# Router weights travel with the scattered rows, ACT weights the results on their way out of PSUM, and part of the shared expert joins x early

### What is the reference?

```python
h = _layernorm(x, axis=-1) * (1 + cb) + sb
x = x + gb * _L0_ffn_ref(h, ...)
# _L0_ffn_ref, for each token:
shared = down_s(silu(gate_s(h)) * up_s(h))           # an expert that every token uses
scores, indices = top_k(sigmoid(router(h)), 2)       # two of eight experts
scores = scores / sum(scores)
combined = sum over the two experts e: scores[e] * down_e(silu(gate_e(h)) * up_e(h))
return shared + combined
```

### Which lines change?

A row in `rows_dram` gets two more numbers (`ROW = D + 2 + TOP`), the two router weights, which ACT writes with a second small instruction beside the first expert. `wts` now holds one round only. In `y_rows` DVE picks the weight that belongs to the block's expert (two more `scalar_tensor_tensor` of 128x4, and an addition in `y_rows_out`), and ACT multiplies with it as it copies the down result out of PSUM: four activations of 128x128 with a scale for each partition, in place of one of 128x512. `copy_y_out` gets a wait for `y_rows_out` of the same block.

At the end of each turn of blocks DVE runs a new function, `add_shared`: shared results of one step times gb, added to `xs` (two `tensor_tensor` of 128x512). Nine of them stand in the turns and two behind the last block. `combine` adds the two expert results (128x512), adds the shared result for steps 11 to 15 only, and multiplies with gb, so POOL's `finish` keeps only the addition to `xs`. `y_in` becomes a ring of four, which takes over the places of `ew_in` and of `y_out`, and the shared expert's steps 11 to 13 all stand ahead of the first combine.

```diff
-ROW = D + 2
+ROW = D + 2 + TOP
-        y_in = pairs[:, 0:2048].rearrange("p (u n k d) -> p u n k d", u=2, n=ST, k=TOP)
+        y_in = pairs[:, 0:4096].rearrange("p (u n k d) -> p u n k d", u=RING, n=ST, k=TOP)
-            def load_y(j, u, k):
-                if not (isinstance(k, int) and k == 0):
-                    sp.wait_ge(s_comb, j - 1)
+            def load_y(j):
+                if j >= RING:
+                    sp.wait_ge(s_comb, j - RING + 1)
...
-            load_y(0, 0, 0)
-            load_y(1, 1, 0)
-            with sp.Fori(1, STEPS // 2) as k:
-                for u in range(2):
-                    load_y(k * 2 + u, u, k)
-                    store_out(k * 2 + u - 2)
+            for j in range(RING):
+                load_y(j)
+            for j in range(RING, STEPS):
+                load_y(j)
+                store_out(j - RING)
...
             def finish(j, u):
-                alone(s_comb, j + 1)
-                gate = gb_all[:, ds(j * (STEP // T), STEP // T), :]...
-                g.tensor_tensor(a4, a4, gate, ALU.mult).then_inc(s_gated, 1)
                 alone(s_gated, j + 1)
                 rows = xs[:, ds(j * ST, ST), :]
                 g.tensor_tensor(rows, rows, acc[:, u, :, :], ALU.add).then_inc(s_fin, 1)
...
-                a.activation(token_rows[:, :, D + 1], top_f[:, :, 0], ACT.Copy).then_inc(s_e0, 1)
+                a.activation(token_rows[:, :, D + 1], top_f[:, :, 0], ACT.Copy)
+                a.activation(token_rows[:, :, D + 2:ROW], wts[:, :, :], ACT.Copy).then_inc(s_e0, 1)
...
-                a.activation(y_out[:, u, :, :], DN[half][:, 0:BT * D]..., ACT.Copy).then_inc(s_yo, 1)
+                sc.wait_ge(s_id, v + 1)
+                for n in range(BT):
+                    last = a.activation(y_out[:, u, n, :], DN[half][:, n * D:(n + 1) * D], ACT.Copy, scale=y_wt[:, u, n:n + 1])
+                last.then_inc(s_yo, 1)
...
+                for t, same in ((0, ALU.is_equal), (1, ALU.not_equal)):
+                    v.scalar_tensor_tensor(y_part[:, u, t, :], erows[:, u, :, D + 1], block_e[:, ds(m, 1)],
+                                           erows[:, u, :, D + 2 + t], same, ALU.mult)
...
+                v.tensor_tensor(y_wt[:, u, :], y_part[:, u, 0, :], y_part[:, u, 1, :], ALU.add)
                 v.tensor_copy(y_row[:, u, :], y_known[:, u, :]).then_inc(s_id, 1)
...
+            def add_shared(j):
+                alone(s_xcp, j + 1)
+                dve.wait_ge(s_gb, 16)
+                step = h_all[:, ds(j * STEP, STEP)]
...
+                v.tensor_tensor(step4, step4, gates_of(j), ALU.mult).then_inc(s_part, 1)
+                alone(s_part, j + 1)
...
+                v.tensor_tensor(rows, rows, step, ALU.add).then_inc(s_added, 1)
+            def combine(j):
...
+                if j >= 2:
                     alone(s_fin, j - 1)
-                for t in range(TOP):
-                    for n in range(ST):
-                        ins = v.scalar_tensor_tensor(acc[:, u, n, :], y_in[:, u, n, t, :], ..., ALU.mult, ALU.add)
+                v.tensor_tensor(acc[:, u, :, :], y_in[:, j % RING, :, 0, :], y_in[:, j % RING, :, 1, :], ALU.add).then_inc(s_comb, 1)
+                alone(s_comb, j + 1)
+                if j >= EARLY:
+                    alone(s_xcp, j + 1)
+                    v.tensor_tensor(flat, flat, h_all[:, ds(j * STEP, STEP)], ALU.add).then_inc(s_part, 1)
+                    alone(s_part, j + 1)
...
+                v.tensor_tensor(a4, a4, gates_of(j), ALU.mult).then_inc(s_gated, 1)
...
+            for j in range(TURNS, EARLY):
+                add_shared(j)
+            for j in range(EARLY + 2, STEPS):
+                sh_times(j - 2, j % 2)
                 sh_low(j, j % 2)
-                sh_times(j - 1, (j - 1) % 2)
-                for n in range(2):
-                    m = (j - EARLY - 2) * 2 + n
-                    combine(m, n, m // 2)
+            combine(0)
+            sh_times(STEPS - 2, STEPS % 2)
+            combine(1)
             sh_times(STEPS - 1, (STEPS - 1) % 2)
-            for m in range((STEPS - EARLY - 2) * 2, STEPS):
-                combine(m, m % 2, m // 2)
+            for j in range(2, STEPS):
+                combine(j)
```

54 lines of the change are left out of this document (23 added, 31 removed).

### What does the profiler show before the change?

How to read it: one execution, slowest core, us unless ns; L and a number is a source line. 1 busy time by engine, 2 the same in 40 slices (tenths; PEclk the granted TensorE clock), 3 DMA queues, 4 the chain that set the end, 5 groups by cost and what they waited for, 6 DMA issues and landing times.

```text
span 1373.4 us, 37709 instructions
## 1 busy us (share of the span) xinstructions
PE 1271.8 (93%) x10935; PEld 1057.4 (77%) x10935; DVE 1113.2 (81%) x3120; ACT 822.4 (60%) x2077; POOL 924.6 (67%) x1426
## 2 busy tenths in 40 slices
PE   6999999999999999999999999999999799999540
PEld 5888878888888888878887878888878699998430
DVE  7889888898989898988989898888966355555397
ACT  5666666666666666666666666666654355555210
POOL 3445667677676867677776867676685277777665
PEclk9999999999999999999999999999999899999875
DMA  8710102012020202022020202021120466664154
GB/s 245 227 65 33 56 21 81 34 67 100 0 101 6 94 17 83 23 77 72 28 101 0 101 15 85 19 81 35 68 102 30 130 195 191 189 179 123 47 171 150
DMA packets 88440, 118.29 MB, mean 86 GB/s; under 512 B 9652, under 2 KB 52327, under 8 KB 88384
## 3 DMA queue, kind: packets, MB, share of 16 engines
q1 hardware_dynamic: 79296, 100.67, 23.5%
q0 software_dynamic: 9088, 16.94, 3.6%
HBM read 50.13 MB, written 61.08 MB: 81 GB/s over the span
## 4 chain that ended last, share of the span: by engine, by line
PE 63%; DVE 22%; issue 6%; DMA 3%; POOL 3%; DVEq 1%; SPq 0%; ACT 0%; POOLq 0%
PE head_banks L1532 11%; PE bank L1543 9%; PE bank L1553 8%; PE bank L1456 7%; PE bank L1457 7%; PE bank L1458 7%; DVE pairs L1145 5%; DVE pairs L1141 5%; PE head_banks L1783 3%; PE bank L1783 2%; DVE A L1167 2%; DMA pairs<-y_dram 2%; DVE pairs L1150 2%; PE bank L1494 2%; PE bank L1495 2%
## 5 line engine op out<-in xcount | busy, mean ns | idle before, releaser
L1456 PE MATMUL bank<-h_hi,big 128*128 128x256 f32 x768 | 237.2, 309 | 3.2 <-DVE h_lo L992 2.8
L1141 DVE TENSOR_TENSOR_SCAN pairs<-pairs 128x128 f32<-128x128 f32 x512 | 230.1, 489 | 2.4 <-issue 0.4
L1532 PE MATMUL head_banks<-pairs 64*128 64x128 f32 x2048 | 225.8, 297 | 3.2 <-DVE A L1167 1.9
L1543 PE MATMUL bank<-A,shared 128*64 128x256 f32 (+1 forms) x2048 | 223.0, 339 | 0.2 <-POOL A L497 0.2
L1145 DVE TENSOR_TENSOR_SCAN pairs<-pairs,cap 128x128 f32<-128x128 f32 x512 | 219.9, 469 | 0.0
L497 POOL TENSOR_SCALAR_AFFINE_SELECT A<-A 128x256 f32<-128x256 f32 x256 | 113.7, 444 | 154.8 <-ACT A L801 153.8
L1457 PE MATMUL bank<-h_lo,big 128*128 128x256 f32 x768 | 216.8, 282 | 0.0
L1458 PE MATMUL bank<-h_hi,big 128*128 128x256 f32 x768 | 216.4, 282 | 0.0
L1532 PEld LDWEIGHTS head_banks<-pairs 64*128 64x128 f32 x2048 | 155.5, 186 | 60.2 <-issue 41.6
L673 POOL DMA_INDIRECT y_dram<-pairs,y_row x156 | 154.2, 989 | 70.5 <-issue 47.0
L1167 DVE COPY_PREDICATED A<-causal,head_banks 128x384 f32<-128x384 int32 x256 | 149.8, 585 | 63.7 <-PE head_banks L1532 63.4
(11 more groups left out here) (196 smaller groups left out, 2819.2 us busy)
## 6 DMA issues: line engine op xcount, KB each, us to landing
rows_dram<-pad_row SPq DMA_DIRECT2D x17, 2080.0 KB, 8.2
ga_all<-rows_dram SPq DMA_DIRECT2D x39, 260.0 KB
pairs<-y_dram SPq DMA_DIRECT2D x16, 512.0 KB, 3.7
pairs<-in_L_ffn_gate_w_dram SPq DMA_DIRECT2D x39, 128.0 KB
pairs<-in_L_ffn_up_w_dram SPq DMA_DIRECT2D x39, 128.0 KB
ga_all<-in_L_ffn_down_w_dram SPq DMA_DIRECT2D x39, 128.0 KB
mod_rows<-mod_rows_dram SPq DMA_DIRECT2D x32, 128.0 KB, 3.2
h_all<-h_tile SPq DMA_DIRECT2D x16, 256.0 KB
```

The lines of the kernel that those rows point to most:

```text
L1141: v.tensor_tensor_scan(F[:, par, cols], ga_t[:, par, cols], ga_t[:, par, cols], 1.0, ALU.mult, ALU.min)
L1456: t.matmul(dst, hi, m_hi, start=True, stop=False)
L1532: last = t.matmul(S[:, h, c * P:(c + 1) * P], keys[rows, :], queries[rows, :], start=True, stop=True)
L1543: last = t.matmul(O[h * DK:(h + 1) * DK, k * P:T], v_sb[:, k, vcols], blocks.rearrange("p c t -> p (c t)"), start=(k == 0), stop=(k == CHU ...
```

### What were the times without the change?

| | |
|---|---|
| median of 3 runs | 1371.21 us (1370.53 to 1371.8) |
| the profiled execution's own time | 1375.14 us |
| its span in the profile | 1373.4 us, mean granted TensorE clock 0.973 |
| PE busy | 1271.8 us (93%) |
| DVE busy | 1113.2 us (81%) |
| ACT busy | 822.4 us (60%) |
| POOL busy | 924.6 us (67%) |

### Did it help?

Faster: a run takes 1.1% less time than it did.

The changed kernel takes **1356.19 us** (median of 4 runs, 1354.8 to 1357.52); the kernel before, run beside it on the same chip, takes 1371.51 (4 runs, 1370.53 to 1372.37). The ratio is 0.9888, 95% interval 0.9871 to 0.9906: 15.3 us faster. The forecast was 1351.1, range 1344 to 1361: the direction and the range hold, and the gain is 5 us short of the forecast.

The account below looks back on a forecast made before the run. It took POOL's scatters to bound the blocks' end, PE just behind, and DVE the tail. Tail -25.4, scatter start +0.8, scatters held back +4.5, attention 0 sum to -20.1: 1371.2 - 20.1 = 1351.1 us, range 1344 to 1361.

Parts of the forecast that it names:

- Tail, -25.4: Tail: combines of 2.3 us for steps 2 to 10, 3.0 for 11 to 15, ending at 1348.0; -25.4 us.
- a step of load and store needs 2.63 us of transfers: Tail: one load and one store take 2.63 us, sixteen 42 us, to 1338.6; transfers the next bound, close behind DVE.
- rival A: Tail: the lock is shorter and transfers set the pace at 2.63 us a step; 1346 to 1350, chance 0.13.
- Start of the scatters, +0.8: First block: ACT's copy of 0.60 us becomes four of 1.1 to 1.56 in all, delaying the first scatter; +0.8 us.
- the cover that the prediction counted on: Blocks: products end 1.86 us ahead of PE's next gate matmul; 0.75 us are left after longer copies and `y_part`.
- rival D: Blocks: ACT's copies and `y_part` exceed the 1.86 us ahead of PE; slower than before, chance 0.04.
- Scatters held back, +4.5: Blocks: `add_shared` on DVE delays POOL's scatters in nine turns, about 2.0 + 1.2 + 1.3 us; +4.5, bounds +1 and +15.
- the lock-in: Late blocks: DVE's waits in `y_rows_out` could cost 0.45 in each of the last ten scatters; a third taken, 1.3 us.
- rival C: Blocks from about the twentieth: scatters fall into step with DVE, each loses 0.45; +8 or +15, 1355 to 1362, chance 0.17.
- the bound of 0.47 us for one meeting: Blocks: a scatter meeting a DVE instruction with two SBUF inputs loses 0.47 us by the trace.
- Attention, "0, at most +2": Attention: one more ACT instruction in 15 rounds, rows 8 bytes longer in transfers, pads 1.5% larger; 0, at most +2 us.
- Rival B: Tail: POOL's addition costs DVE its whole 1.30 us instead of 0.83, +6.6 us over 14 steps; 1357.7, chance 0.13.

Follow-up runs that it names:

- `dve_add`: Changed kernel with POOL's final addition to x of each step done by DVE instead; 1351.9 us, ratio to before 0.9843.
- `dve_pairs`: Changed kernel with additions to x on DVE and steps 2 to 15 combined two at once, instructions in turns; 1350.46 us, ratio to before 0.9844.
- the last kernel: Changed kernel with `one_write`, `dve_pairs`, and `add_shared` moved to where DVE idles; 1341.92 us, ratio to before 0.9775.
- `add_late`: Changed kernel without `add_shared` in the turns, nine of eleven pairs directly ahead of the first combine; 1359.65 us, ratio to before 0.9906.
- `add_early`: Changed kernel without `add_shared` in the turns: five pairs ahead of block 0, two behind the last block, four before the first combine; 1354.24 us.
- second profile: The kernel before, unchanged, profiled again; the profiled execution took 1373.19 us with a span of 1371.3.
- `act_twice`: Kernel before with ACT's write of the first expert split into two instructions, same bytes; 1371.19 us, ratio to before 0.9991.
- `no_write`: Changed kernel without the second ACT instruction, which puts the weights into the rows; rows stay 528 bytes; 1355.83 us, ratio to before 0.9878.
- `wts_fixed`: Kernel before with `wts` held for one round only, at a fixed place, rows still 520 bytes; 1372.3 us, ratio to before 1.0003.
- `rows_wide`: `wts_fixed` with rows of 528 bytes instead of 520, the new columns never written by the rounds; 1374.96 us, ratio to before 1.0026.
- `add_double`: Changed kernel with two more 128x512 DVE instructions with two SBUF inputs behind each `add_shared`; 1359.2 us, ratio to before 0.9895.
- `one_write`: Changed kernel with weights and experts in one tile, so one ACT instruction writes all three row columns; 1352.02 us, ratio to before 0.9849.

### Why the prediction came out as it did

**Tail, -25.4: right, -26.0 or -26.1 measured.** Steps 2 to 10 were put at 2.3 and are 2.27, steps 11 to 15 at 3.0 and are 3.06; DVE's wait in step 15 of the shared work, put at up to 2 us, is 0.88 + 1.10. The last addition and store are as forecast. In a step's sum the errors cancel, which is luck: a dependent instruction costs 0.79 and not 0.70, an independent one 0.61, and the meeting with L687 0.87 instead of 0.83 (0.79 + 0.61 + 0.87 = 2.27). The estimate that a step of load and store needs 2.63 us of transfers, which made rival A start at 1346, was too high: steps went by at 2.27, and at 2.19 in `dve_add`, without a wait for a load. It took a share of 0.64 at 191 GB/s for what transfers need, 298 at a full share; full stretches moved 355 (`dve_pairs`) and 372 (the last kernel), by which a step's 0.786 MB is 2.1 to 2.2 us. That the transfers are the next bound was right: their share was already 0.97 between 1315 and 1335 us of the changed kernel, at 310 GB/s.

**Start of the scatters, +0.8: the copies are +0.54 of it.** Four pieces take 1.14 us, near the cheaper of the two rows I chose between, not the dearer (L914 lasts 0.37 by itself, but one starts every 0.26). PE waited for the products in two blocks only, 1.7 us in all, so the cover that the prediction counted on held, and rival D with it.

**Scatters held back, +4.5: right in kind, 5.5 in this profile.** From first to last scatter the five kernels with `add_shared` in the turns take 204.3 to 206.0 us and the five profiles of kernels that have no `add_shared` at all 200.2 to 200.7: means of 205.1 and 200.5, so 4.6 is the fairer size and the forecast is as good as exact in its sum. Its parts are less so. Sorted by the DVE instruction that overlaps a scatter's start: ten meetings with the two of `add_shared` cost 3.1 us (forecast 2.0), L1360 is met nine times instead of six, +0.9 (1.2), and L1207 of the late shared steps four times, +1.4, where the lock-in was put at 1.3. The price of a random meeting was too low: four turns in a row are exactly 20.0 us apart (1127.27 to 1187.27), so once in step every turn has two long scatters, beside L1360 and beside L1403, of 0.4 each. That is rival C's mechanism on a small scale; it did not take all late blocks, as C had it. DVE's waits for scatters did grow as foreseen (18.2 us in 15 cases behind the row numbers, against 3.4 in 6), and cost nothing there. That a 128x512 DVE instruction with two SBUF inputs holds a scatter is borne out by `add_late` and `add_early`; the bound of 0.47 us for one meeting was a little low (0.52 at 1245.09). That tiny ones don't is borne out by the rows: all eleven scatters of the changed kernel that start beside L1380 take 0.97 or 0.98. The Trainium skill (SBUF — State Buffer, section SBUF: two separate sides) names instructions that use two ports for the starving of transfers issued from GpSimd, a condition that the prediction left out; its section Who interferes with whom infers that a `tensor_tensor` doesn't do it. L1403 and L1406 are such, and by `add_late` and `add_early` they do it here: the measurement decides. Whether it is the writing of descriptors that waits, or the reading of the scatter's row numbers from SBUF, no run here separates.

**Attention, "0, at most +2": this step failed.** It is +3.7 us against the second profile of before. I had asked what one more ACT instruction and 8 bytes more in a transfer cost. The first costs nothing (`act_twice`, `no_write`), and nothing waits for the second. What costs is the wider row (`wts_fixed` and `rows_wide`): by the rows, its distance in SBUF makes two POOL instructions 0.05 us longer in every sequence, 0.2 a round, and a schedule in which DVE and POOL meet often makes it 0.33; this last part is read off and not tried. The cost did not come with an added operation: a changed layout reached instructions of the old code that read and write the tile. The range held all the same, but not by its reasons: it was drawn for rivals A, B and C, and had room for a term of 3.7 us that none of them has.

**Against the median.** The sum of spans was set against a median of before whose own profile lay 3.9 over it. The second profile shows that 2 us of that were chance ahead of the first scatter, so the spans' difference of 18.8 (1373.4 and 1354.6) overstates the gain; 16.7 by the second profile and 15.3 by the medians are the fair numbers. Against the 16.7 the forecast's 20.1 lacks the attention (3.7, against 0.8 forecast for all ahead of the first scatter) and 1.0 in the scatters, and is 0.6 short in the tail: 3.4 us. The 1.4 that are left of the miss of 4.8 lie between profiles and medians.

**Rival B** (POOL's addition costs DVE its whole length): 0.87 of 1.27, near the 0.83 that the earlier trace rows gave for the narrow instructions. The number was right, but 0.83 is no fixed price of L691, and neither is 0.87: it is what is left of POOL's addition when the DVE instruction starts, less some 0.15 (1.01 left, 0.87 lost; 0.45 left, 0.30 lost; and before, about 0.98 left and 0.83 lost). The two kernels let them meet at nearly the same place. By the Trainium skill (same page, SBUF: two separate sides) the one that starts first holds the shared pair for its whole instruction and the other fully blocks; a wait for the rest of the instruction, which is what that comes to, agrees with all three, and with the scatters too, which lose what is left less 0.11 to 0.14.

### What carries over to other kernels?

When a tile's row gets longer, list every instruction that touches the tile, not only the new ones and the transfers: here 0.05 us more in each of four GpSimd instructions came with a round 0.33 longer. Work that reads two SBUF tensors on DVE is cheap only where GpSimd issues nothing and computes nothing: put it where DVE waits for a third engine, ask whether one of its inputs can come from PSUM (such instructions delayed no scatter here), and prefer to give DVE the whole of a chain over sharing it with GpSimd. Where instructions depend on each other in a row, do two items in turns, and ask first whether the transfers can take the faster pace.

### What did the runs show of the hardware that was not expected?

- An in-place GpSimd addition to two rows of 128 fp32 for each partition takes 743 ns with rows 528 bytes apart and 691 with 520 (L555, 30 instances each); the multiplication ahead of it takes 805 and 757 (L553). Why the distance matters is open.
- A 128x512 fp32 DVE instruction with two SBUF inputs lets the next start after 0.61 us, and after 0.79 if that one needs its result, though the profile shows each as 0.69 long.
- A scatter issued from GpSimd is delayed only if it starts while such a DVE instruction runs, by what is left of that instruction less 0.11 to 0.14 us (23 of 23 in the changed kernel; the longest, in `add_double`, takes 1.50 us instead of 0.97). An instruction of the same size with one input in PSUM does nothing to it, nor does one of 128x4.
- A program's attention round has two lengths, 62.26 and 62.61 us, in one and the same execution. `add_early` and `dve_add`, whose attention code is the changed kernel's, ran ten and eight of thirteen rounds at 62.93 instead of 62.60 in their profiles. What tips a round was not tried.
- `one_write` gains 4.2 us with no less work than `no_write`. By the profiles (4.3) it is 2.1 to the last `update_x`, where its rounds take 62.44 instead of 62.60, 1.1 from there to the first scatter, and 1.4 in the scatters; the last two are within what profiles of the same code differ by. Which of its tiles' places shortens the rounds is open.
